# Cross-attention with a routed feed-forward layer: the output projection in three passes over split operands, one tile less in TensorE's final sums, and other places for the last groups' routing steps

## The diff under test

The output projection's weights are split by ScalarE (high part) and GpSimd (low part), and the attention result by ScalarE and VectorE, and each product becomes three passes. The weights are requested as soon as the centred query weights are made, into the buffer that the query's weights held, instead of behind the stretch of values and tokens. The transpose of the attention result moves ahead of the gates and of the transposed probabilities. In the routing of the last groups, masks, ranks, places and two scatters change places with other work. Tile 13 is summed by VectorE instead of TensorE, GpSimd adds the pairs of two tiles more, the sum of tile 14 is done before the last item's down product, VectorE's sums lie beside the last four items, and the stores of summed tiles are issued once the reads of all summed groups have landed. Some tiles get another home in SBUF, to make room.

```diff
--- before.py
+++ after.py
@@ -70,10 +70,12 @@
 ITEMS = TILES + TILES_B
 LAST_EXPERT = EARLY + TILES_B - 1
 
-POOL_SUMS = 5
-SUM_GROUPS = ((0, 2), (2, 2), (4, 2), (6, 2), (8, 2), (10, 2), (12, 1))
-PSUM_TILES = (13, 14, 15)
+POOL_SUMS = 6
+SUM_GROUPS = ((0, 2), (2, 2), (4, 2), (6, 2), (8, 2), (10, 2), (12, 2))
+PSUM_TILES = (14, 15)
 READS = SUM_GROUPS + tuple((t, 1) for t in PSUM_TILES)
+
+SUMS_BESIDE = {ITEMS - 4: (0,), ITEMS - 3: (1, 2), ITEMS - 2: (3, 4), ITEMS - 1: (5, 6)}
 LOGIT_COL, COUNT_COL = DIM, DIM + 32
 RANK_COL, PEAK_COL = DIM, DIM
 TABLE_LINKS = 11
@@ -182,10 +184,11 @@
     early += 2 * BATCH * KEYS
     assert early <= ROW_BUFS * ROW
 
-    wq_c, wo = (sb(n, KT * DIM) for n in ("wq_c", "wo"))
-
-    attn_both = sb("attn_both", 2 * DIM)
-    wq, attn, attn_t = attn_both[:, :], attn_both[:, 0:DIM], attn_both[:, DIM:2 * DIM]
+    wq_c = sb("wq_c", KT * DIM)
+    wo_hi, wo_lo = sb("wo_hi", KT * DIM, F32R), sb("wo_lo", KT * DIM, F32R)
+
+    w_in_full = sb("w_in_full", KT * DIM)
+    wq = wo = w_in_full[:, :]
     gate = sb("gate", KT * EXPERTS)
     bias_b = sb("bias_b", EXPERTS)
     w_stage = sb("w_stage", STAGES * PART)
...
@@ -222,7 +224,8 @@
     v_rows0 = sb("v_rows0", CHUNKS * HD)
     probs, probs_t = sb("probs", PCOLS), sb("probs_t", PCOLS)
 
-    th, score, ranked, top8 = (sb(n, 4 * EXPERTS) for n in ("th", "score", "ranked", "top8"))
+
+    th, score, ranked, top8 = (v_rows0[:, cols(n, 4 * EXPERTS)] for n in range(4))
     top8_i = sb("top8_i", 4 * EXPERTS, U32)
     onehot, picked, picked_r = (sb(n, 4 * TOPK * EXPERTS) for n in ("onehot", "picked", "picked_r"))
     chosen, ranks2, dest_f = (sb(n, 4 * TOPK) for n in ("chosen", "ranks2", "dest_f"))
@@ -249,6 +252,8 @@
     act_s, hid = sb("act_s", DIM), sb("hid", 2 * DIM)
     h_hi, h_lo = sb("h_hi", DIM, F32R), sb("h_lo", DIM, F32R)
     v_raw = hid[0:KEYS, 0:BATCH * DIM]
+
+    mean_of = hid[:, 0:P]
     v_rows = v_rows0[:, :], act_s[:, 0:CHUNKS * HD]
     is_mine, shares = sb("is_mine", TOPK), sb("shares", TOPK)
     share, place = sb("share", TILES_B), sb("place", TILES_B, I32)
...
@@ -301,6 +306,9 @@
             sp.dma_start(turned[:, 1:3, :], xt_tiles[:, 1:3, :]).then_inc(s["xt1_in"], 16)
             sp.dma_start(resid_tiles[:, 1:3, :], x_tiles[0][:, 1:3, :]).then_inc(s["x1_in"], 16)
 
+            sp.wait_ge(s["centred"], 1)
+            sp.dma_start(wo, wot).then_inc(s["wo_in"], 16)
+
 
             sp.wait_ge(s["v_stored"], 16)
             sp.wait_ge(s["filled"], 16)
@@ -311,7 +319,6 @@
                 sp.dma_start(to[0:CHUNK_REST, WHOLE_CHUNKS, :],
                              value_rows[b, WHOLE_CHUNKS * P:, :]).then_inc(s[f"v_in{b}"], 16)
             sp.dma_start(turned[:, 3:9, :], xt_tiles[:, 3:9, :]).then_inc(s["xt2_in"], 16)
-            sp.dma_start(wo[:, :], wot).then_inc(s["wo_in"], 16)
             sp.dma_start(resid_tiles[:, 3:TILES_PER_BATCH, :], x_tiles[0][:, 3:, :]).then_inc(s["x2_in"], 16)
             for n, part in enumerate(PART_ORDER):
                 if n == STAGES:
@@ -343,6 +350,8 @@
             token_rows = results[0:RESULTS, :].rearrange("(t k) d -> t (k d)", k=TOPK)
             for n, (t, tiles) in enumerate(READS):
                 sp.dma_start(sum_tiles[:, t:t + tiles, :], rows_of(token_rows, t, tiles)).then_inc(c_in[n], 16)
+
+            sp.wait_ge(c_in[len(SUM_GROUPS) - 1], 16)
             for n, (t, tiles) in enumerate(SUM_GROUPS):
                 sp.wait_ge(s["c_sum"], n + 1)
                 sp.dma_start(rows_of(out, t, tiles), resid_tiles[:, t:t + tiles, :]).then_inc(s["c_out"], 16)
@@ -424,6 +433,11 @@
 
             query_scale(0)
             for i in range(TILES):
+                if i == 1:
+                    pool.wait_ge(s["wo_high"], 1)
+                    for kt in range(KT):
+                        pool.tensor_tensor(wo_lo[:, cols(kt)], wo[:, cols(kt)], wo_hi[:, cols(kt)].bitcast(F32),
+                                           ALU.subtract).then_inc(s["wo_low"], 1)
                 for t in SCATTERS.get(i, ()):
                     scatter(t)
                 parts = parts_at(i)
@@ -436,10 +450,11 @@
                 for n in parts[2:]:
                     low_part(n)
 
+            scatter(10)
             norm_scale(TILES - 2)
-            scatter(10)
+            scatter(11)
             norm_scale(TILES - 1)
-            for t in range(11, TILES):
+            for t in range(12, TILES):
                 scatter(t)
 
             for j in range(TILES_B):
@@ -461,7 +476,7 @@
         @block.scalar
         def _(act):
             act.dma_start(ctx_t, ctxt).then_inc(s["ctx_in"], 16)
-            act.dma_start(wq[:, :], wqt).then_inc(s["wq_in"], 16)
+            act.dma_start(wq, wqt).then_inc(s["wq_in"], 16)
             act.dma_start(wv, wvt).then_inc(s["wv_in"], 16)
             act.dma_start(gate[:, :], gatet).then_inc(s["gate_in"], 16)
             act.dma_start(bias_b[:, :], bias.partition_broadcast(P)).then_inc(s["bias_in"], 16)
@@ -561,6 +576,9 @@
             act.dma_start(value_rows.rearrange("b (h k) d -> k b h d", k=KEYS),
                           v_raw.rearrange("k (b h d) -> k b h d", b=BATCH, d=HD)).then_inc(s["v_stored"], 16)
             for i in range(TILES):
+                if i == 1:
+                    act.wait_ge(s["wo_in"], 16)
+                    act.activation(wo_hi[:, :], wo, ACT.Copy).then_inc(s["wo_high"], 1)
                 if live(i - 3):
                     normed_rows(i - 3)
                 if live(i - 4):
@@ -569,24 +587,24 @@
                 for t in SHARED_SPLIT.get(i, ()):
                     shared_high(t)
                 peaks(i)
-                high_parts(parts_at(i)[2:])
                 exponentials(i, 0)
                 exponentials(i, 1)
                 if live(i + 1):
                     copied(q_hi[:, :], q_b[:, 0:DIM], "q_ps", i + 2, "q_high")
+                if live(i - 1):
+                    copied(h_hi[:, :], a_b[:, 0:DIM], "at_ps", i, "at_out")
                 if live(i - 4):
                     logits(i - 4)
-                if live(i - 1):
-                    copied(attn_t[:, :], a_b[:, 0:DIM], "at_ps", i, "at_out")
                 probs_out(i, 0)
                 probs_out(i, 1)
                 probs_out(i, 2)
+                high_parts(parts_at(i)[2:])
 
             tokens_t(TILES - 4)
             normed_rows(TILES - 3)
             act.activation(silu_table[:, :], silu_table[:, :], ACT.Silu)
             tokens_t(TILES - 3)
-            copied(attn_t[:, :], a_b[:, 0:DIM], "at_ps", TILES, "at_out")
+            copied(h_hi[:, :], a_b[:, 0:DIM], "at_ps", TILES, "at_out")
             logits(TILES - 3)
             normed_rows(TILES - 2)
             shared_high(4)
@@ -666,8 +684,12 @@
                 dve.wait_ge(s["pv_ps"], t + 1)
                 dve.reciprocal(row_inv[:, :].unsqueeze(2), heads[:, :, HD:HV]).then_inc(s["inv_done"], 1)
                 dve.wait_ge(s["inv_done"], t + 1)
-                tt(v3(attn[:, :], HEADS), heads[:, :, 0:HD],
+                tt(v3(x_t[:, cols(t)], HEADS), heads[:, :, 0:HD],
                    row_inv[:, :].unsqueeze(2).to_broadcast([P, HEADS, HD]), ALU.mult).then_inc(s["normed"], 1)
+
+            def attended_low(t):
+                dve.wait_ge(s["at_out"], t + 1)
+                tt(h_lo[:, :], a_b[:, 0:DIM], h_hi[:, :].bitcast(F32), ALU.subtract).then_inc(s["at_low"], 1)
 
             def query_low(t):
                 dve.wait_ge(s["q_high"], t + 1)
@@ -780,7 +802,7 @@
             stt(k_raw_lo, r_b[:, 0:2 * BATCH * KEYS], float(HD) ** -0.5, k_raw_hi.bitcast(F32),
                 ALU.mult, ALU.subtract).then_inc(s["k_low"], 1)
             dve.wait_ge(s["mean_ps"], 1)
-            tt(v3(wq_c[:, :], KT), v3(wq[:, :], KT), a_b[:, 0:DIM].unsqueeze(1).to_broadcast([P, KT, DIM]),
+            tt(v3(wq_c[:, :], KT), v3(wq, KT), a_b[:, 0:DIM].unsqueeze(1).to_broadcast([P, KT, DIM]),
                ALU.subtract).then_inc(s["centred"], 1)
             dve.wait_ge(s["masked"], 4)
             dve.wait_ge(s["k_low"], 1)
@@ -809,6 +831,9 @@
                     route_masks(g)
                 if live(i + 1):
                     query_low(i + 1)
+                if live(i - 1):
+                    attended_low(i - 1)
+                if live(i + 1):
                     stats_mean(i + 1)
                     stats_variance(i + 1)
                 if i == 0:
@@ -824,6 +849,8 @@
                 g = group_ending(i - CHOICE)
                 if g is not None:
                     route_choice(g)
+                    if i == TILES - 1:
+                        route_masks(g)
                 for t in SHARED_SPLIT.get(i, ()):
                     shared_low(t)
 
@@ -890,13 +917,13 @@
                     shared_added(n)
 
             before, before_last, last = range(len(GROUPS) - 3, len(GROUPS))
+            ranks_picked(before)
+            placed(before)
             residual(TILES - 2)
             residual_mean(TILES - 2)
             residual_variance(TILES - 2)
```

(49 more changed lines are left out.)

## The computation

```python
# x: (2, 1024, 256), ctx: (2, 77, 256); 16 heads of 16, all float32
x = x + attention(layernorm(x), ctx)          # below
x = x + ffn(layernorm(x))

# attention
q = (query @ w_q.T).reshape(B, T_q, 16, 16); k, v = the same of kv_source with w_k, w_v
attn = softmax(einsum('bqhd,bkhd->bhqk', q, k) * 16 ** -0.5)
out = einsum('bhqk,bkhd->bqhd', attn, v).reshape(B, T_q, 256) @ w_o.T

# ffn: 8 experts, top 2, and a shared expert, all 256 wide
scores = sigmoid(xf @ gate_w.T)
_, sel = top_k(scores + expert_bias, 2)
top_scores = take_along_axis(scores, sel, axis=1)
# each (token, expert) pair: row = xf[token] * score; h = silu(row @ w1[e].T) * (row @ w3[e].T)
# out_r = (h @ w2[e].T) * score
shared = silu(xf @ sw1.T) * (xf @ sw3.T) @ sw2.T
out = shared.at[tok_idx].add(out_r)
```

## Baseline

| | |
|---|---|
| median of 3 runs | 301.26 us (300.66 to 304.22) |
| the profiled execution | 300.97 us, span 299.2 us |
| TensorE busy | 281.3 us, 94% of the span |
| VectorE busy | 184.8 us, 62% |
| ScalarE busy | 165.9 us, 55% |
| GpSimd busy | 140.8 us, 47% |
| mean granted clock of TensorE | 0.983 |
| TensorE busy from 150 to 168 us | 11.64 of 18 us, granted clock 0.87 |
| TensorE busy from 168 to 260 us | 92.00 of 92 us |
| TensorE busy from 288 to 299 us | 6.48 of 11 us |

### Its profile

The page is one execution under the profiler, slowest core; times in us unless marked ns, Lnnn a source line. Parts: engine busy times, 40 slices in busy tenths (PEclk is TensorE's granted clock), DMA queues, the critical chain, the costliest instruction groups (busy, mean ns, idle before and its releaser), DMA issues.

```text
span 299.2 us, 6574 instructions
## 1 busy us (share of the span) xinstructions
PE 281.3 (94%) x1995; PEld 248.3 (83%) x1995; DVE 184.8 (62%) x700; ACT 165.9 (55%) x405; POOL 140.8 (47%) x232
## 2 busy tenths in 40 slices
PE   8689999999999999999966799999999999999976
PEld 7478888889988897888855698998988888888865
DVE  1648655556765676666764376666776666654655
ACT  2147787777777565546422155665665555554421
POOL 8004876666699727562751003333333333333360
PEclk9999999999999999989979799999999999999999
DMA  7269633333341002110235323333333333211787
GB/s 234 21 161 406 225 106 91 99 103 102 107 142 44 35 17 81 66 72 6 101 131 127 92 54 108 99 105 105 107 108 109 106 106 103 81 56 66 264 337 247
DMA packets 24284, 35.37 MB, mean 118 GB/s; under 512 B 8155, under 2 KB 15195, under 8 KB 24123
## 3 DMA queue, kind: packets, MB, share of 16 engines
q1 hardware_dynamic: 17216, 24.30, 26.3%
q0 software_dynamic: 3408, 9.41, 9.0%
q10 hardware_dynamic: 3627, 1.25, 1.7%
HBM read 22.07 MB, written 12.87 MB: 117 GB/s over the span
## 4 chain that ended last, share of the span: by engine, by line
PE 86%; DMA 4%; DVE 3%; issue 2%; ACT 2%; POOL 1%; SPq 0%; another core or an unknown queue 0%; DVEq 0%; POOLq 0%
PE psum L985 14%; PE psum L987 13%; PE psum L986 13%; PE psum L1055 11%; PE psum L991 9%; PE psum L1044 6%; PE psum L1009 5%; PE psum L1071 5%; PE psum L1038 2%; DMA lists<-rows,dest 2%; PE psum L1089 2%; DMA value_rows<-hid 1%; PE psum L1124 1%; POOL lists L413 1%; PE psum L1030 1%
## 5 line engine op out<-in xcount | busy, mean ns | idle before, releaser
L448 POOL DMA_INDIRECT results<-probs_t,place x39 | 37.2, 955 | 79.9 <-ACT probs_t L555 79.9
L1055 PEld LDWEIGHTS psum<-vals,probs_t 128*128 128x128 f32 x320 | 38.0, 192 | 3.3 <-issue 2.6
L1055 PE MATMUL psum<-vals,probs_t 128*128 128x51 f32 x320 | 39.8, 274 | 0.3 <-DVE vals L623 0.3
L422 POOL TENSOR_TENSOR w_lo<-w_stage,w_hi 128x256 fp32r<-128x256 f32 x54 | 37.8, 730 | 4.7 <-ACT w_hi L496 4.6
L413 POOL DMA_INDIRECT lists<-rows,dest x32 | 31.6, 988 | 16.7 <-DVE dest L758 9.1
L849 DVE TENSOR_TENSOR h_lo<-psum,h_hi 128x256 fp32r<-128x256 f32 x55 | 23.3, 424 | 22.4 <-ACT h_hi L471 20.8
L985 PE MATMUL psum<-w_lo,h_hi 128*128 (+1 forms) x110 | 31.7, 288 | 5.0 <-DVE h_lo L849 5.0
L797 DVE TENSOR_REDUCE row_max<-psum 128x16 f32<-128x1232 f32 x16 | 23.0, 1440 | 21.5 <-PE psum L987 21.3
L540 ACT ACTIVATE act_s<-psum,share 128x256 f32<-128x256 f32 x39 | 18.5, 475 | 32.0 <-issue 25.8
L985 PE MATMUL psum<-w_lo,x_hi 128*128 (+1 forms) x82 | 35.8, 436 | 0.0
L987 PE MATMUL psum<-w_hi,x_hi 128*128 (+1 forms) x82 | 32.4, 395 | 0.0
(11 more groups left out here) (169 smaller groups left out, 681.0 us busy)
## 6 DMA issues: line engine op xcount, KB each, us to landing
w_stage<-in_ffn SPq DMA_DIRECT2D x27, 256.0 KB, 2.7
probs<-lists SPq DMA_DIRECT2D x39, 131.0 KB
w_hi<-results SPq DMA_DIRECT2D x6, 512.0 KB, 6.3
out_x<-resid SPq DMA_DIRECT2D x6, 256.0 KB, 2.7
lists<-pad_rows SPq DMA_DIRECT2D x9, 131.0 KB
resid<-in_x SPq DMA_DIRECT2D x1, 1024.0 KB, 10.2
w_hi<-results SPq DMA_DIRECT2D x4, 256.0 KB, 9.8
x_t<-in_xt SPq DMA_DIRECT2D x1, 896.0 KB, 8.4
```

Source lines behind the costliest of these rows:

```text
L422: pool.tensor_tensor(w_lo[:, to], w_stage[:, of], w_hi[:, to].bitcast(F32), ALU.subtract).then_inc(s["split_lo"], 1)
L448: pool.indirect_dma_start(results, bass.IndirectOffsetOnAxis(ap=place[:, j:j + 1], axis=0), y_rows[:, cols(par)], None).then_inc(b_out[par ...
L1055: last = mm(o_b[:, head_base(c) * HV:(head_base(c) + VHEADS) * HV], probs_t[:, cols(c, P)], vals[:, cols(batch * CHUNKS + c, VHEADS * HV)] ...
```

## A guess before measuring

TensorE was taken to bound the attention loop and 168 to 288 us, the routing chain 150 to 168 us, then the tail. Savings 2.0 + 1.8 + 2.0 = 5.8 us, from 301.3 to 295.5 us, range 292.6 to 298.8.

## On the chip

The kernel now needs 2.6% more time.

| | before | after |
|---|---|---|
| median of 10 runs each | 302.17 us (298.97 to 305.88) | 309.28 us (306.81 to 312.38) |
| ratio after to before | | 1.0259, 95% interval 1.021 to 1.0309 |
| the profiled execution, its span | 300.97 us, 299.2 us | 312.15 us, 310.4 us |
| mean granted clock of TensorE | 0.983 | 0.94 |

The changed kernel is slower by 2.6%, where 295.5 us had been forecast.

A forecast was written before the change was run, and what follows sets the result against it.

The forecast's parts named there:

- A tile's projection falls from 0.86 to 0.72 us.: Attention loop: three passes of split operands replace the float32 projection on TensorE, saving 0.15 us a tile, 2.3 us in sixteen.
- VectorE has the low part's 0.42 us to spare outside the tiles that close a group, at a price of 0.3 us in all; the loop gives 2.0 us.: Attention loop: VectorE mostly has room for the low part's 0.42 us a tile; 0.3 us taken back, 2.0 us gained.
- The early weights move into an idle stretch of the queues.: Attention: the earlier request of the output weights falls where the queues are idle; no time was counted for it.
- The places come 2.5 us sooner, of which 1.8 us can be had.: Middle, routing to first expert list: places about 2.5 us sooner; of TensorE's 3.4 us wait, 1.8 us counted as gain.
- The tail gives 2.0 us.: After the last product: of three 1.3 us sums, one goes to VectorE, one fills a wait; 2.2 us, 2.0 counted.
- The strongest way to a slower kernel: Low part late on VectorE delays row maxima 0.5 us a tile, clock drops, tail sums stall: 308 us; slower given 0.04.

## Afterwards

### Why the prediction was wrong

**The main cause.** The change makes GpSimd's subtractions, which build the low parts of the split weights, run while VectorE builds the masked values of the two batches. This slows VectorE: its multiply of 128x160 took 844 ns instead of 321, its copy of 128x30 716 instead of 188. The row maxima of the attention scores, next on VectorE, come late, TensorE rests for them, and its granted clock falls behind the rest (0.52 instead of 1.00 in the 3.5 us from 22.5 us, with the projection's part alone). The projection's part alone made the kernel slower by 3.1% (310.05 us). Two waits that hold GpSimd's low parts until the values are built, and change nothing else, brought the changed kernel's ratio to before from 1.0259 (1.021 to 1.0309) to 1.0064 (1.0008 to 1.0119). So by these ratios some three quarters of the loss are this overlap and what the clock adds to it; by medians of all executions, 7.1 us over before and 4.2 us with the waits, it is two fifths.

**How the overlap came about.** The output weights are now requested early, so their high part is made from 17.81 us and GpSimd makes their low part from 18.52 us, into the first batch's values (17.95 to 19.4 us). For the second batch, VectorE has the attention result's low part to do first (0.41 us at 24.48 us) and starts the values at 26.64 us instead of 26.09, while the feed-forward weights, requested from 18.39 us instead of 19.28 as this transfer no longer stands ahead of them, let GpSimd start at 26.58 us instead of 27.16. Before, GpSimd had missed VectorE by 0.2 us. The Trainium skill says of this, on the page SBUF — State Buffer, section Who interferes with whom: "A DVE instruction with two SBUF inputs contends with a GpSimd instruction that reads SBUF". The trace agrees: the multiplies with two inputs in SBUF start 0.78 us apart while GpSimd's subtractions take 0.76 us each, so one of VectorE's goes with each of GpSimd's.

**Step by step.**

- *A tile's projection falls from 0.86 to 0.72 us.* Right for the steady tiles (the difference of the two figures is 0.14 us, 2.2 us in sixteen, where the forecast said 0.15 and 2.3). Between the fifth and the ninth tile the row maxima come 7.6 us apart instead of 7.76. But the loop as a whole did not get it, even with the two waits: from the fourth to the thirteenth tile it took 69.2 us instead of 69.6. Behind the ninth tile's maxima GpSimd's subtractions run beside VectorE's placing of a group, where a copy and a multiply-add of 128x8 took 0.65 us each instead of 0.16, and that tile took 8.48 us instead of 7.88.
- *VectorE has the low part's 0.42 us to spare outside the tiles that close a group, at a price of 0.3 us in all; the loop gives 2.0 us.* This is the step that failed. With the projection's part alone the last tile's maxima started 8.6 us later (137.01 instead of 128.45 us), not 2.0 us sooner. Only the length of VectorE's own work was counted; what it and the early weights move, and the low part of the weights on GpSimd, stood in the sum at nothing. The second tile, where VectorE also prepares keys and values of the second batch, was not looked at, and neither was GpSimd's work beside it.
- *The early weights move into an idle stretch of the queues.* Right for the queues, and beside the point, as their arrival starts work on GpSimd.
- *The places come 2.5 us sooner, of which 1.8 us can be had.* The mechanism was right. With this order alone the last places came 4.3 us sooner and the kernel took 299.11 us, a ratio of 0.9932 (0.988 to 0.9984), about 2 us. Counted from the last tile's maxima they came at 20.9 us there and at 25.2 us before; in the whole change it was 24.8 us, and with the two waits 23.1 us, so beside the other parts most of this gain was lost, and with the waits half of it.
- *The tail gives 2.0 us.* Mis-sized. Alone it gave 0.5 us in the trace and nothing that can be timed (0.9989, 0.9952 to 1.0026). VectorE's sums stand ahead of the last items' low parts on the in-order engine, and two of them, which took 0.79 and 1.21 us beside GpSimd's where one alone takes 0.68, make TensorE rest 2.46 us where it had rested 0.93. In the whole change the stretch from the last result scatter to the last store's issue is 22.7 us instead of 21.8, with a granted clock of 0.92 in it.
- The strongest way to a slower kernel was named as the low part on the in-order VectorE holding up the row maxima, with the clock falling, at 308 us. The maxima and the clock were the path, but not by 0.5 us in each tile: in the steady tiles the low part costs nothing, and the loss falls in the second and third tile and near the end of the loop. That the time came so near (309.28 us) is luck.

**The clock's share.** With the projection's part alone, the granted clock was 0.50 from 128.5 to 135 us, and the last tile's maxima came 11.8 us behind those ahead of them, before 8.4 us. With the two waits it was 10.3 us. So in these traces, one of each kernel, part of what the waits gave back lies 100 us behind them. Why it does was not tried, and there is a rival to the overlap at this place: a late signal. In the changed kernel ScalarE copied the transposed maxima at 129.10 us, though the trace has their transpose done at 127.26 us, and TensorE rested 1.79 us for the copy; before, it copied them at 122.26 us, 0.2 us behind the transpose, and TensorE did not rest. The lag was 1.2 us with the projection's part alone and 1.1 us with both waits, so it does not tell these two apart, but the loss of both against before it may.

**What stays open.** With both waits the kernel is still 0.6% slower than before, though routing alone gives 0.7%. In its trace the last maxima start 2.7 us later than before the change, 2.4 us of it from the last three tiles, and the tail takes 1.0 us more (22.8 instead of 21.8 us, granted clock 0.93 instead of 1.00). Putting the gates ahead of the attention transpose again took away a rest of 0.6 us, brought one of 0.9 us, and left the time the same as far as these runs can tell (1.0049 beside 1.0064). Why the clock falls in the tail of the whole change and not in that of the tail's part alone, with the same rest of 2.5 us, stays open.

### What to carry to other kernels

Work that is taken off a saturated TensorE and given to VectorE and GpSimd can cost more than it saves if these two then run on SBUF operands side by side; look in the timeline at what each of them does at the moment where the new work, or the earlier arrival of a transfer, puts it. Look at the start of a pipelined loop by itself: its first tiles carry preparation that the steady ones lack, and here two rests of about 1.5 us were each followed by some 3 us at the lower clock, 18 products in 3.5 us instead of 29. If an overlap hurts, a wait on a counter that is there anyway can undo it, as two did here for most of it by the ratios.

### What the runs showed of the hardware that was not expected

- Small instructions of VectorE are held up as much as large ones: beside GpSimd's subtractions the 128x8 multiply-add for the places took 646 ns instead of 164.
- Other engines can start late on a result of TensorE. In the kernel before, ScalarE waited 2.96 us, and in the one with the routing order alone 5.63 us, for a transpose that the trace has as done, and VectorE waited 4.67 us in the latter, while GpSimd went on scattering; the view of waits calls it "remote". Waits with this name, of 1.1 us and more, are in all eight traces, beside the scatters to the lists. What it is was not settled.
